# Attention and experts on one core: four units of maxima in each period, a shorter lead, and the first queries and keys loaded through POOL's queue

**Profile.** One profiled execution on the slowest core, in us unless ns is written; L12 is line 12 of the kernel. 1 busy time (PEld: TensorE's weight loads), 2 busy tenths in 40 slices (PEclk: granted clock), 3 DMA queues, 4 the chain that ended last, 5 costly groups with the idle time before them and its releaser, 6 DMA issues. The chain is left out here.

```text
span 5343.2 us, 72426 instructions
## 1 busy us (share of the span) xinstructions
PE 4598.9 (86%) x23588; PEld 2967.6 (56%) x23589; DVE 2653.9 (50%) x4360; ACT 1865.0 (35%) x3446; POOL 1850.6 (35%) x1266
## 2 busy tenths in 40 slices
PE   6859999999999999999989968888899989998510
PEld 5645444444444444444435557777788878887500
DVE  4328875687748775787625542222222222221167
ACT  1214556655565556555541111111222222222100
POOL 0004566655665556556640044000111111111055
PEclk8878999999999999999999989999999999999755
DMA  4433222221222211221124432222211131112478
GB/s 163 166 122 78 60 67 64 75 67 46 70 65 80 65 57 54 64 71 43 53 92 168 154 139 78 79 80 77 101 59 59 59 140 58 59 58 97 155 238 271
DMA packets 254973, 500.74 MB, mean 94 GB/s; under 512 B 29504, under 2 KB 100545, under 8 KB 252113
## 3 DMA queue, kind: packets, MB, share of 16 engines
q1 hardware_dynamic: 201908, 343.38, 18.5%
q0 software_dynamic: 43680, 138.35, 9.7%
q10 hardware_dynamic: 9216, 16.78, 0.8%
HBM read 305.17 MB, written 192.72 MB: 93 GB/s over the span
## 5 line engine op out<-in xcount | busy, mean ns | idle before, releaser
L657 DVE TENSOR_REDUCE mparts<-psum 128x1 f32<-128x512 f32 (+2 forms) x2176 | 1364.4, 681 | 543.9 <-PE psum L546 270.6
L432 POOL TENSOR_TENSOR both<-probs 128x1024 f32<-128x1024 f32 x512 | 1214.7, 2394 | 928.2 <-ACT probs L607 928.1
L607 ACT ACTIVATE probs<-psum 128x512 f32<-128x512 f32 x2176 | 1193.4, 599 | 911.2 <-PE psum L515 716.2
L541 PE MATMUL psum<-ks,qs 96*128 96x512 f32 (+2 forms) x2816 | 1017.6, 407 | 76.6 <-DVE mparts L657 56.6
L872 PE MATMUL psum<-wbuf,e_xh 128*128 (+1 forms) x3200 | 945.3, 377 | 110.5 <-issue 107.5
L515 PE MATMUL psum<-qs,ks 97*128 97x512 f32 x2176 | 924.8, 436 | 32.9 <-ACT probs L607 24.0
L541 PEld LDWEIGHTS psum<-ks,qs 96*128 96x128 f32 x2816 | 525.8, 199 | 612.9 <-DVE mparts L657 448.1
L872 PEld LDWEIGHTS psum<-wbuf,e_xh 128*128 128x128 f32 x3200 | 598.1, 191 | 189.1 <-issue 139.9
L556 PE MATMUL psum<-probs,vs 128*32 128x512 f32 x4352 | 603.0, 627 | 0.0
L872 PE MATMUL psum<-wbuf,e_xl 128*128 (+1 forms) x1600 | 592.5, 370 | 0.0
L1262 POOL COPY idx<-rlist 128x1 int32 x136 | 25.1, 184 | 1488.9 <-PE psum L863 1020.4
(11 more groups left out here) (158 smaller groups left out, 4208.3 us busy)
## 6 DMA issues: line engine op xcount, KB each, us to landing
wbuf<-w_dram SPq DMA_DIRECT2D x18, 2816.0 KB, 13.7
qs<-q_dram POOLq DMA_DIRECT2D x93, 512.0 KB, 6.8
r_dram<-y SPq DMA_DIRECT2D x136, 256.0 KB, 2.0
raw<-in_w_all SPq DMA_DIRECT2D x64, 396.0 KB, 4.2
w_dram<-whi SPq DMA_DIRECT2D x64, 396.0 KB, 2.4
w_dram<-wlo SPq DMA_DIRECT2D x64, 396.0 KB, 3.1
xt<-in_x_t POOLq DMA_DIRECT2D x16, 1024.0 KB, 7.2
q_dram<-qhi SPq DMA_DIRECT2D x64, 256.0 KB, 2.1
```

The lines of the kernel that those rows point to most:

```text
L432: pool.tensor_tensor(both[:, k % 2, u:u + 2, :], probs[:, a % RING, u:u + 2, :], probs[:, b % RING, u:u + 2, :], ALU.add).then_inc(s_both, 1)
L541: mm = nc.tensor.matmul(psum[:, bank, i * w:(i + 1) * w], qs[r][0:SR, h + i, cols], ks[batch(g) % 2][0:SR, k:k + w], start=(i == 0 or not ...
L607: nc.scalar.activation(probs[:, p % RING, u, :], psum[:, score_bank(n), :], ACT.Exp, scale=SCALE).then_inc(s_ex, 1)
L657: nc.vector.reduce_max(mparts[:, g % MB, h:h + n, c], psum[:, max_bank(m), :].rearrange("p (h w) -> p h w", w=w), axis=AX.X).then_inc(s_re ...
```

**Old kernel.**

| what | value |
|---|---|
| time, median of 3 | 5338.01 us (5334.2 to 5342.85) |
| profiled execution | 5344.99 us, span 5343.2 us |
| granted TensorE clock, mean | 0.932 |
| PE busy | 4598.9 us (86%) |
| DVE busy | 2653.9 us (50%) |
| ACT busy | 1865.0 us (35%) |
| POOL busy | 1850.6 us (35%) |

**Task.**

```python
q = (hidden_states @ Wq.T).reshape(b, t, H, D).transpose(0, 2, 1, 3)
k = hidden_states @ Wk.T
v = hidden_states @ Wv.T
q = apply_rope(q)          # turns by the head's index
k = apply_rope(k[:, None])
v = v[:, None]
scores = jnp.einsum('bhqd,bokd->bhqk', q, k) * scaling
causal = jnp.tril(jnp.ones((t, t), dtype=bool))
scores = jnp.where(causal[None, None], scores, -jnp.inf)
probs = jax.nn.softmax(scores, axis=-1)
attn = jnp.einsum('bhqk,bokd->bhqd', probs, v)
...
x = _layernorm(x + _L0_attn_ref(x, ...), axis=-1)
x = _layernorm(x + _L0_ffn_ref(x, ...), axis=-1)   # 8 experts, two per token, and a shared one
```

**Patch.** The shift of tile g moves from the first period of tile g-1 to two periods ahead of tile g's own first one (never ahead of tile g-1's first). Units of tile g may stand up to the period before the shift. The most units in one period become 5 in the first 64 periods and 4 in all others. In the projections SP no longer issues the loads of the first queries and keys between its stores; POOL issues them after its last input load, once the stores of the first sequence are done. The semaphores of these loads become those of the ring.

```diff
@@ projections, sync
-                def store_chunks(i):
+                with sp.Fori(0, NCH // 2) as i:
                     for r in range(2):
                         c = 2 * i + r
...
-                with sp.Fori(0, NCH // 2 - 1) as i:
-                    store_chunks(i)
-                for r in range(2):
-                    sp.wait_ge(s_kv[r], 32 + 32 * (T // CH // 2))
-                    sp.wait_ge(s_q[r], 32 + 32 * (T // CH) * (NG // 2))
-                load_keys(sp, ks_first, vs_first, s_k_first, 0)
-                load_queries(sp, qs_first, s_q_first, 0)
-                store_chunks(NCH // 2 - 1)
@@ projections, gpsimd, after the loop of input loads
                 pool.wait_ge(s_list, 16)
+                for r in range(2):
+                    wait_alone(pool, s_kv[r], 32 + 32 * (T // CH // 2))
+                    wait_alone(pool, s_q[r], 32 + 32 * (T // CH) * (NG // 2))
+                load_keys(pool, ks_first, vs_first, s_k_first, 0)
+                load_queries(pool, qs_first, s_q_first, 0)
@@ attention
-        most = lambda p: 5 if p < 40 else 3 if tile(periods[p][0]) < 4 else 4 + (p % 3 > 0)
+        most = lambda p: 5 if p < 64 else 4
...
+        shift_at = [None] + [max(first[g - 1], first[g] - 2) for g in range(1, TILES)]
+        shift_in = {p: g for g, p in enumerate(shift_at) if p is not None}
...
         for p in reversed(range(NP)):
-            while left and len(of_period[p]) < most(p) and units[left - 1][0] >= 2 and p <= last[units[left - 1][0] - 2]:
+            while left and len(of_period[p]) < most(p) and units[left - 1][0] and p < shift_at[units[left - 1][0]]:
                 left -= 1
                 of_period[p].insert(0, left)
...
             items += [("scores", p, u) for u in range(UN // 2)]
-            items += [("shift", g + 1)] if j == 0 and g + 1 < TILES else []
+            items += [("shift", shift_in[p])] if p in shift_in else []
             items += [("scores", p, u) for u in range(UN // 2, UN)]
...
@@ tensor (scalar and sync alike, with negate and write_row)
-                            if u == UN // 2 and j == 0 and g + 1 < TILES:
-                                shift(g + 1)
+                            if u == UN // 2 and p in shift_in:
+                                shift(shift_in[p])
```

More of the change, by code:

```diff
@@ L91, in build @@
     vs_first = sb(mid, "vs0", [P, QT, D])
-    s_q_first, s_k_first = sem(mid, "s2_q_first"), sem(mid, "s2_k_first")
+    s_q_first, s_k_first = sem(mid, "s2_q0"), sem(mid, "s2_k0")
     def load_queries(eng, q, s, c):
@@ L406, in attention @@
             wlo = sb(st, "wlo", [P, SPLIT], f32r)
[L407 to L412, removed]
+            s_q = [s_q_first] + [sem(st, f"s2_q{r}") for r in range(1, SLOTS)]
+            s_k = [s_k_first, sem(st, "s2_k1")]
+            q_loaded = lambda c: (s_q[c % SLOTS], Q_LOADS * (c // SLOTS) + Q_LOADS)
+            k_loaded = lambda b: (s_k[b % 2], K_LOADS * (b // 2) + K_LOADS)
             s_it, s_ex, s_pv, s_oc = sem(st, "s2_it"), sem(st, "s2_ex"), sem(st, "s2_pv"), sem(st, "s2_oc")
@@ L487, in _ @@
                         g, j = periods[p]
-                        if j == 0 and g + 1 < TILES:
-                            write_row(g + 1)
+                        if p in shift_in:
+                            write_row(shift_in[p])
                         if p in piece_at:
@@ L645, in _ @@
                         for u in range(UN):
-                            if u == UN // 2 and j == 0 and g + 1 < TILES:
-                                negate(g + 1)
+                            if u == UN // 2 and p in shift_in:
+                                negate(shift_in[p])
                             exps(p, u)
```

**Effect.** Run time went down by 3.2%.

The change makes the kernel faster: 5164.14 us (median, 5160.9 to 5173.09) against 5336.1 us of the kernel before on the same chip, a ratio of 0.9679 with a 95% interval from 0.9663 to 0.9696. That is 172 us less. The profiled executions have spans of 5171.4 and 5343.2 us.

A forecast was written before the change was run, and what follows sets the result against it. It took SP's queue, held by query loads, to stall the end of the projections, and TensorE to set attention's pace. Gains of 38 + 30 + 15 + 10 + 5 = 98 us gave 5241 us, 8 in 10 between 5200 and 5285.

The forecast's parts named there:

- both places: End of the projections, where SP's query loads hold back stores, and attention, where TensorE sets the pace and maxima come unevenly.
- the price of uneven periods: Attention: uneven maxima counted through TensorE's listed waits for VectorE, 55.5 us, of which 25 to 35 us go.
- The load: End of the projections: POOL issues the first query and key loads, SP's stores go out when ready; 35 to 40 us gained.
- The prologue: Units ahead of attention's first period: about 20 units shorter, some 5 us gained.
- VectorE's waits: Attention: with four units per period VectorE should keep up; 25 to 35 of 55.5 us of TensorE's waits for maxima go.
- The clock: Attention: the clock falls less after waits, about 10 us gained.
- Empty periods: Attention: fewer periods without maxima, the last such stretch shrinking from 31 periods to 18; about 15 us gained.
- The shift row: Attention, tiles of one or two periods: waits for the shift row stay, as it has no more lead than before.
- strongest way to no gain: Every tile's shift row waits 2 us for VectorE on 64 tiles and POOL's loads stall; ends near 5345 us; slower: 0.02.

**Why the prediction was wrong in size and right in direction.**

The forecast was 5241 us, in a range from 5200 to 5285; the kernel took 5164.14 us. Faster was right, as were both places; the gain was 172 us instead of about 98. The traces split it: 29.0 us at the end of the projections (forecast 38), 16.0 in the prologue (forecast 5), 124.8 in the 544 periods of attention (forecast 30 + 15 + 10 = 55) and 2.0 behind them.

The main cause of the outcome is the even pace of the maxima: four units (each one 128x512 piece of scores that TensorE computes into a bank of PSUM and VectorE reduces) in nearly every period (128 queries of all heads against 128 keys). With the old limit of units per period put back alone (five and four in turn, and stretches of none) the kernel took 5306.37 us, 142 us more than with the change, and its 544 periods took 2311.6 us, the same as before the change (2311.0). With the change they took 2186.2 us.

The step that failed is the price of uneven periods. The forecast took TensorE's waits for VectorE, as the profile lists them, for all that VectorE costs, and gave nothing for delays inside the slots of matmuls. The other terms that were too small are the clock, the empty periods and the prologue.

**The load.** The forecast said that SP's queue, held for 32 us by three query loads, stalls the projections, and that 35 to 40 us come back, little of it lost to shared DMA. With the load alone moved back, the kernel took 5193.45 us, so the load is worth 29 us. The mechanism held and the size was missed by 9 us: beside POOL's loads, one of SP's stores kept its queue for 11.27 us (4.97 with the load moved back) and ScalarE waited 12.6 us once for a store to land (40.2 us before).

**The prologue.** 42 units stood ahead of the first period before, 20 after. The forecast gave this 5 us, about what TensorE's own slots of 0.24 us would take; the trace shows 34.7 us before and 18.7 us after, so 16. Before, VectorE began the 20th of these reductions at 410.05 us and the 42nd at 426.78: 0.76 us for each.

**VectorE's waits.** The forecast said that 25 to 35 of 55.5 us of TensorE's listed waits for VectorE go. Over attention they went from 56.6 to 25.4 us. This term was right, and the mistake lies beside it: it was taken for all that VectorE costs. In five-unit periods the last two matmuls of maxima started some 0.4 us apart instead of 0.24, as their weight loads waited for VectorE to free one of the three banks of the maxima, while TensorE's row showed unbroken work: the two slots took 0.71 us (median), and 0.47 us once the reduction was shorter. To see what VectorE costs, the reduction was cut to half its columns (the other half left out), from 682 to 423 ns: the uneven kernel, with the old limit, gained 146 us (5306.37 to 5160.4) and the even one, with the change, 42 (5164.14 to 5122.04). About 104 of the 142 us come that way. Between the two uneven kernels the listed waits for VectorE fell by 37.2 us only (51.7 to 14.5), and all periods together by 132.0: 82 us in those with five units and 44 in those with four. Compared like with like, the fifth unit costs 0.47 to 0.58 us with the whole reduction and 0.24 us with half.

The page "Perfetto Trace Analysis" of the Trainium skill, section "Identifying the Most-Contended Engine", warns that matmul busy time is no good measure of how near TensorE is to its peak, as matmuls are pipelined, and names the share of peak arithmetic and the weight loads' busy time instead. The traces agree: from 1000 to 2400 us the busy time of matmuls rose by 2.4% (1340.13 to 1371.70 us), that of weight loads by 5.4% (630.63 to 664.80 us), and the number of matmuls by 7.5%.

**The clock.** The forecast gave 10 us to a clock that falls less. Within the periods the time at 1.2 GHz fell from 137.7 to 73.2 us; where TensorE sets the pace, half of the 64.5 us difference, at most 32 us, comes back. The windows before (columns: length, busy us of PE, PEld, DVE, ACT and POOL, PEclk, DMA share, GB/s) show such a fall in one row:

```profile
1680.00:1700.00 20.00, 15.78 (x73) 6.72 (x70) 16.55 (x21) 7.77 (x15) 10.45 (x7) 0.83 0.56 153
```

and the timeline of PE the matmul that ended the wait ahead of it:

```profile
1686.13 0.79 PE L541 MATMUL psum<-ks,qs 96*128 96x512 f32 x1 [4.12 <-DVE mparts L657]
```

The matmul takes 0.79 us instead of 0.40. The Trainium skill's page "TensorE: Matmul & The Clock Gate", section "HAM oscillation — how this bites in real kernels", describes such a case: waits for DMA inside a loop put the array back to the lower clock each time. This trace agrees for one wait, for VectorE, of 4.12 us, with the mean clock of 0.83 around it. These 32 us overlap with VectorE's share: with half the reduction, the uneven kernel's time at 1.2 GHz fell from 121.0 to 54.6 us.

**Empty periods.** The forecast expected about 15 us from fewer periods without units. Their number fell from 76 to 18, and TensorE's listed waits for exponentials from 24.0 to 5.6 us. That is near the forecast, and again the list is not the whole price. With half the reduction, when VectorE hardly lags, the uneven kernel (58 empty periods) still took 37.1 us more for its periods than the even one (18). Compared like with like, an empty period takes 2.69 us (3.55 with the sums of the exponentials), and four units add 0.38 us together, well under their own 0.95, while a fifth adds 0.24 us at the least. So a unit moved from the fifth place into an empty period saves about 0.14 us with half the reduction and 0.37 to 0.45 us with the whole one.

**The shift row.** Before its first scores a tile of queries needs its negated maxima as one more row, written by DMA. The forecast said that the waits for it at small tiles stay. All waits for it rose from 8.9 to 16.7 us, and to 21.7 us with the old limit. The forecast's strongest way to no gain, a wait of 2 us at each of 64 tiles, didn't come: there were seven waits.

**What to carry to other kernels.**

When two streams share an engine, ask what one more piece of the second costs in each slot of the first: here four together cost 0.4 to 0.5 us, about half of their own time, and the fifth alone cost as much, twice its own, so spreading them evenly paid where changing the lead alone did not. Measure it by the distance between the starts of matmuls, or by grouping whole periods by what they hold, and compare only periods that hold the same other work. The list of waits showed a third of what the periods gained, and TensorE's busy time counts such delays as work. A shorter lead can be worth having because it makes room, in buffers, for the even spread; the schedule says so here, no run.

**What the runs showed of the hardware.**

Three loads of 512 KB of queries occupied SP's queue for 31.78 us, and POOL's for 2.00 us.

VectorE's product of two SBUF operands (128x512), once for each tile, took 691 ns at least and up to 5036 ns in the kernel after (median 961); before, the longest was 4806. One of the long ones, before the change, on VectorE:

```profile
1681.25 4.23 DVE L675 TENSOR_TENSOR attn<-o_t,rden 128x512 f32<-128x512 f32 x1
```

and what POOL did in that time:

```profile
1678.76 1.94 POOL L97 DMA_DIRECT2D qs<-q_dram  x3
1680.71 1.91 POOL L439 TENSOR_TENSOR wlo<-raw,whi 128x792 fp32r<-128x792 f32 x1
1682.59 2.33 POOL L432 TENSOR_TENSOR both<-probs 128x1024 f32<-128x1024 f32 x1
```

The product ends at 1685.48 us, soon after the last of these operations of POOL (1684.92), and the 4.12 us wait of TensorE follows from it. The Trainium skill's page "Advanced Engine Details and Errata", section "GPSIMD Details", says that GpSimd shares a read and a write interface with VectorE and conflicts with VectorE's instructions that have two SBUF inputs. The traces agree: in each of the five that were compared (before, after, old limit, and both with half the reduction), the 13 products with no TENSOR_TENSOR of POOL beside them took 691 to 693 ns, and only among the 51 others are there longer ones. No run here took POOL's work away, so the cause is not shown by an experiment. These waits stayed after the change (the longest is 4.9 us) and also with half the reduction (4.6).
